# Own x is centred but not scaled before its transposes; 1/std multiplies the gate products as a row

## Chip, cores and metric

The kernel runs as one program on 8 cores of one Trainium2 chip (two dies of four cores). Each core does its share of the tokens on its own; nothing is exchanged between cores. The time is device microseconds of the slowest core.

## What is computed

```python
xn = layernorm(x)                       # x: 2 batches x 2048 tokens x 512
qf, kf = xn @ Wq.T, xn @ Wk.T           # rank 64; one score matrix, all heads alike
attn = softmax(qf @ kf.T)
s = (attn @ (xn @ Wv.T)) @ Wo.T
g = silu((silu(xn @ w_gate.T) * (xn @ w_up.T)) @ w_down.T)     # hidden 2048
out = x + s * g
```

## The kernel before

**Tiling.** A core owns 512 of its batch's 2048 tokens (4 tiles of 128) and sees the other 1536 (12 tiles, 3 blocks of 512) for keys and values. The contraction over 512 is 4 chunks of 128 (`KD`); hidden 2048 is 16 chunks (`HC`). Every f32 operand is split into a high and a low part of a faster type, and a product of two such operands is three products, (high, high), (high, low), (low, high): `triple`, L344. ScalarE makes the high parts (L568), VectorE subtracts them from the whole (L707); in the listing these two lines stand for many stages, and the tile's name tells which.

**Order of the work.** TensorE runs: a warm-up of 8 products; the fold of Wv and Wo into one matrix, chunk by chunk (`fold_first` L357, 24 half products; `fold_part` L371 for chunks 1 and 2, 24 split products; `fold_whole_part` L350 for the last chunk, four unsplit f32 products); the 16 transposes of own x (`turn` L383), set between the third and fourth of the latter; then the first gate product (`first_gate` L439), up(0), and for each chunk c gate(c), up(c), down(c-1) (L513 to L516). Afterwards attention on values (`attend` L519) and the last product with the folded matrix.

**What runs beside the chunks** is a table, `BESIDE`, filled by hand with `put` (L52, L61 to L88): it names for each stage the chunk and the part (GATE, UP, DOWN, REST) after which ScalarE and VectorE take it, and between which products TensorE does. The stages are the statistics of the other tiles (`stats`), the splitting of the other blocks of x (`split_x`, xr in the trace), the query (`own`), the keys (`keys`, `keys_split`), the scores, their maximum, subtraction, exponentials, and the splits of p and xn. Each engine runs its list strictly in order, and waits on semaphores.

**Own x.** VectorE takes statistics of the four tiles, aggregates, forms 1/std from ScalarE's square root by a Newton step (`own_deviation` L742), and normalises (`normalize` L752: subtract the mean, multiply by 1/std). TensorE turns the normalised tiles; ScalarE copies the turned x as the high part, VectorE makes the low part (L580, L761). Gate, up and query products all read that. The other 12 tiles get 1/std from POOL (`other_deviations` L327) and are normalised late (`norm` in the table).

**Gate and up.** ScalarE applies SiLU straight from the gate's bank (L672), VectorE multiplies with the up bank (L918). gate(c) waits for the SiLU of c-1, up(c) for the multiplication of c-1, since each has one bank.

**Loads.** SP issues nearly all of them in one order (L275 to L300): fold chunks 0 to 2, the four own x tiles, fold chunk 3, then gate and up weights of chunk 0, query and key weights, down weights, and the other blocks; each later weight load waits until its buffer is free.

Of the kernel before, what the change touches and what calls it, by code (L numbers as in the profile page):

```python
# [45 lines left out]
WARM_UP = 8  # L46
GATE, UP, DOWN, REST = range(4)
# [6 lines left out]
def put(stage, indices, *places):  # L54
# [6 lines left out]
put("stats", range(TT, TILES), (0, GATE), (0, DOWN), (2, UP), (2, DOWN), (3, DOWN), (4, GATE))  # L61
put("load_x", [3], (2, UP))
put("split_x", range(KD), (0, DOWN), (1, GATE))
put("own", [0], (1, UP))
put("split_x", range(KD, KD + 2), (1, DOWN))
put("split_x", range(2 * KD, 3 * KD), (3, GATE), (3, UP))
put("sum_wk", [0], (0, UP))
put("centre_wk", [0], (0, DOWN))
put("store_fold", range(1, KD), (0, DOWN), (1, GATE))
put("guess", [1], (4, UP))  # L70
put("keys", [1], (2, GATE))
put("keys_split", [1], (2, UP))
put("split_x", range(KD + 2, 2 * KD), (2, GATE))
put("keys", [2], (3, GATE))
put("keys_split", [2], (3, UP))
put("keys", [3], (4, GATE))
put("keys_split", [3], (4, UP))
put("scores", range(TILES), (5, GATE), (5, UP), (5, DOWN), (6, GATE), (6, UP), (6, DOWN), (7, GATE), (7, UP))
put("find_max", [0], (7, REST))
put("shift", range(TILES), (8, UP), (9, GATE), (9, UP), (10, GATE), (11, GATE), (12, GATE), (13, GATE), (14, GATE))  # L80
put("norm", range(TT, TILES), (4, DOWN), (6, DOWN), (7, UP), (8, UP), (8, DOWN), (9, DOWN), (10, DOWN), (12, UP),
    (13, DOWN), (14, UP), (14, DOWN), (15, GATE))
EXP_AT = 11
# [4 lines left out]
put("split_xn", range(XN_BESIDE), *[(c, GATE) for c in range(8, HC)])  # L88


def build_program():
# [14 lines left out]
    with ExitStack() as ctx:  # L106
# [54 lines left out]
        p_sum = sb("p_sum", [P, N], F32, after_scores)  # L161
        after_scores.close()
# [8 lines left out]
        run_max = sb("run_max", [P, N], F32)  # L171
# [8 lines left out]
        turned = sb("turned", [P, N], F32)  # L180
        max_row = sb("max_row", [P, N], F32)
        rinv = sb("rinv", [P, TT], F32)
# [12 lines left out]
        GATE_BANK = [0] + [B_GATE] * (HC - 1)  # L195
# [6 lines left out]
        wv_last_loaded = [sem(f"wv_last_loaded{i}") for i in range(2)]  # L202
# [5 lines left out]
        wvo_lo, wk_added = sem("wvo_lo"), sem("wk_added")  # L208
# [5 lines left out]
        xn_ready, xn_hi_ready, xn_lo_ready = sem("xn_ready"), sem("xn_hi_ready"), sem("xn_lo_ready")  # L214
# [43 lines left out]
        def _(sp):  # L258
# [23 lines left out]
            for i, half in enumerate(HALVES):  # L282
                sp.dma_start(fold_whole[:, KD - 1, WV, half], wvo[KD - 1, :, WV, half]).then_inc(wv_last_loaded[i], 16)
            load_gu(0)
# [26 lines left out]
        def _(pool):  # L311
# [14 lines left out]

            def other_deviations(_):  # L327
# [12 lines left out]
        @block.tensor  # L340
        def _(pe):
# [8 lines left out]
            def fold_whole_part(k):  # L350

                pe.wait_ge(wvo_loaded[KD - 1], 16)
                pe.wait_ge(wv_last_loaded[k // 2], 16)
                mm(ps[:, k, :], fold_whole[:, KD - 1, WV, k * P:(k + 1) * P], fold_whole[:, KD - 1, WO, :],  # L354
                   start=False, stop=True).then_inc(fold_done, 1)

            def fold_first(n, i):  # L357
# [5 lines left out]
                else:  # L363
                    pe.wait_ge(wvo_lo, 2 * n + i)
# [6 lines left out]
            def fold_part(j, i):  # L371

                a, b = SPLIT[-i]
                if i == 0:
                    pe.wait_ge(wo_hi_ready, j + 2)
                    pe.wait_ge(wv_hi_ready, j + 2)
                else:
                    pe.wait_ge(wvo_lo, 2 * j + 2 + i)
                for k in range(KD):
                    mm(ps[:, k, :], fold[a][:, j, WV, k * P:(k + 1) * P], fold[b][:, j, WO, :],  # L380
                       start=False, stop=False)

            def turn(t):  # L383

                pe.wait_ge(xn_ready, t + 1)
# [81 lines left out]
            def up(c):  # L467
                wait(pe, mul_done, c)
                for k in range(KD):
                    for i, (a, b) in enumerate(SPLIT):  # L470
# [4 lines left out]
                        last = mm(ps[:, B_UP, :], (gu_hi, gu_lo)[a][c % 2][:, 1, k, :], xt_own[:, b, k, :],  # L475
# [49 lines left out]
            pe.wait_ge(silu_done, HC)  # L525
# [40 lines left out]
        def _(act):  # L566
# [3 lines left out]
            def split_gu(c, part):  # L570
                act.wait_ge(gu_loaded[c % 2], 16 * (c // 2 + 1))
# [21 lines left out]
            def make_keys(n):  # L593
                act.wait_ge(keys_done, n)
                wait(act, k_sum_ready, n - 1)
# [6 lines left out]
            def make_own(_):  # L602
                act.wait_ge(own_done, 1)
                copy(qs[0:RANK, HI, :], ps[0:RANK, B_SIDE, :])
                copy(qs[RANK:P, HI, :], ps[0:RANK, B_SIDE, :])
                copy(keys[0:RANK, 0:N], ps[RANK:P, B_SIDE, :]).then_inc(own_hi, 1)

            def scores(j):
# [3 lines left out]
                if j < TT:  # L612
                    copy(p_whole[:, j, :], ps[:, B_SIDE + j % 2, :]).then_inc(s_copied, 1)
                else:

                    act.wait_ge(newton_done, NEWTON_STEPS)
                    nc.scalar.activation(p_whole[:, j, :], ps[:, B_SIDE + j % 2, :], ACT.Copy,
                                         scale=rstd[:, j:j + 1]).then_inc(s_copied, 1)
# [5 lines left out]
            def split_p(j):  # L624
                act.wait_ge(exp_done, j + 1)
                copy(p_hi[:, j, :], p_whole[:, j, :]).then_inc(p_hi_ready, 1)

            def split_xn(j):
                act.wait_ge(xn_ready, j + 1)
                copy(xn_hi[:, j, :], xn_whole[:, j, :]).then_inc(xn_hi_ready, 1)  # L630
# [5 lines left out]
            def store_fold(k):  # L636
# [4 lines left out]
                      "keys": make_keys, "keys_split": split_keys, "own": make_own, "scores": scores,  # L641
# [10 lines left out]
            for j in range(1, KD - 1):  # L652
                act.wait_ge(wvo_loaded[j], 16)
                copy(fold_hi[:, j, WO], fold_whole[:, j, WO]).then_inc(wo_hi_ready, 1)
            act.wait_ge(aggr_ready, TT)
            nc.scalar.activation(std[:], mv[:, 0:TT, 1], ACT.Sqrt, bias=eps_col[:, 0:1]).then_inc(std_ready, 1)
            store_fold(0)
            split_gu(0, GATE)
            split_gu(0, UP)
            for k in range(KD):  # L660
                turn(k)
            act.wait_ge(wqk_loaded, 16)
            copy(wqk_hi[:], wqk_whole[:]).then_inc(wqk_hi_ready, 1)
            act.wait_ge(wqk_hi_ready, 1)
            nc.scalar.activation(std[:, 0:1], ones_square[:, 0:1], ACT.Silu)
# [21 lines left out]
            for t in range(TT):  # L687
                nc.scalar.activation(g[:, t, :], ps[:, t, :], ACT.Silu).then_inc(g_ready, 1)
# [13 lines left out]
        def _(dve):  # L702
# [27 lines left out]
            def guess():  # L730
# [5 lines left out]
                link(ins)  # L736
                link(nc.vector.tensor_scalar(v, mv[:, TT:TILES, 1], EPS, None, ALU.add))
# [4 lines left out]
            def own_deviation():  # L742


                v, y, r = mv[:, 0:TT, 1], newton[:, 0:TT], rstd[:, 0:TT]
                dve.wait_ge(std_ready, 2)
                link(nc.vector.reciprocal(r, std[:]))
                link(nc.vector.scalar_tensor_tensor(y, r, -0.5, r, ALU.mult, ALU.mult))
                link(nc.vector.scalar_tensor_tensor(y, v, EPS, y, ALU.add, ALU.mult))
                link(nc.vector.scalar_tensor_tensor(r, y, 1.5, r, ALU.add, ALU.mult))  # L750

            def normalize(t):  # L752

                if t >= TT:
                    dve.wait_ge(newton_done, NEWTON_STEPS)
                nc.vector.tensor_scalar(xn_whole[:, t, :], xn_whole[:, t, :], mv[:, t, 0:1], rstd[:, t:t + 1],
                                        ALU.subtract, ALU.mult).then_inc(xn_ready, 1)
# [35 lines left out]
            def make_own(_):  # L793
                dve.wait_ge(own_hi, 1)
                rest(qs[0:RANK, LO, :], ps[0:RANK, B_SIDE, :], qs[0:RANK, HI, :])
                rest(qs[RANK:P, LO, :], ps[0:RANK, B_SIDE, :], qs[0:RANK, HI, :])
# [56 lines left out]
            def split_p(j):  # L853
# [8 lines left out]
                rest(p_lo[:, j, :], p_whole[:, j, :], p_hi[:, j, :]).then_inc(p_lo_ready, 1)  # L862

            def split_xn(j):
                dve.wait_ge(xn_hi_ready, j + 1)
                dve.wait_ge(xt_done, KD)
# [116 lines left out]
```

## Time and profile before

| | us |
|---|---|
| median of 3 runs (lowest to highest) | 228.12 (228.06 to 228.39) |
| the profiled execution | 228.1 |
| its span, slowest core (core 2) | 226.6 |
| spans of the eight cores | 225.2 to 226.6 |
| TensorE busy, core 2 | 220.1 (97%) |
| VectorE, ScalarE, POOL busy | 159.4, 113.9, 4.3 |

The span runs from a core's first to its last instruction; what lies around it is the rest of the execution's time. TensorE's busy time counts products one after the other, weight loads beside them. An f32 product shows as two instructions.

### The profile page before, as it was taken

The page shows a single profiled execution, that of the slowest core. Times are in us where ns is not written, and L with a number is a line of the kernel's source. Part 1 is how long each engine was busy: PE and PEld are TensorE (multiplying, and loading weights), DVE is VectorE, ACT ScalarE, POOL GpSimd, SP SyncE. Part 2 cuts the span into 40 slices and gives each one's busy share as a digit, 9 for nine tenths or more (in the row PEclk, how much of TensorE's full clock was granted, in tenths as well). Part 3 has the DMA queues.
Part 4 walks back from the last instruction along what each step waited for, and adds up shares of the span by engine and source line. Part 5 has one row for each costly group of instructions (what it writes and reads, how often), then busy time and mean ns, then how long its engine had stood idle before and what let it go on. Part 6 is the DMA issues. An engine that isn't in the chain of part 4 may idle for free.

```text
span 226.6 us, 3437 instructions; the slowest of 8 cores (225.2 to 226.6 us)
## 1 busy us (share of the span) xinstructions
PE 220.1 (97%) x986; PEld 181.9 (80%) x986; DVE 159.4 (70%) x297; ACT 113.9 (50%) x199; POOL 4.3 (2%) x20
## 2 busy tenths in 40 slices
PE   7699999999999999999999999999999999999994
PEld 7576888888888888888888888888888888888883
DVE  2485997986995957588986674988620899962255
ACT  4205887554664556563344288474316999302200
POOL 1000000000005000000000000000000000000000
PEclk9969999999999999999999999999999999999999
DMA  6999987795214030504404412422103900000013
GB/s 145 257 311 306 344 234 307 197 250 204 77 64 137 5 139 1 142 0 140 136 15 130 139 33 108 142 85 57 46 0 97 276 0 1 0 3 0 0 46 139
DMA packets 10193, 26.69 MB, mean 118 GB/s; under 512 B 960, under 2 KB 1984, under 8 KB 9536
## 3 DMA queue, kind: packets, MB, share of 16 engines
q1 hardware_dynamic: 9744, 25.17, 35.7%
q10 hardware_dynamic: 432, 1.31, 1.8%
q8 instruction: 8, 0.13, 0.2%
q14 instruction: 9, 0.07, 0.1%
HBM read 24.38 MB, written 2.10 MB: 117 GB/s over the span
## 4 chain that ended last, share of the span: by engine, by line
PE 94%; DMA 3%; DVE 0%; SPq 0%; ACT 0%; issue 0%; DVEq 0%; ACTq 0%
PE ps L347 43%; PE ps L475 19%; PE ps L521 19%; PE ps L380 3%; PE ps L426 3%; DMA fold_whole<-wvo 3%; PE ps L407 2%; PE ps L354 2%; PE ps L442 1%; PE ps L387 1%; SPq L276 0%; ACT fold_hi L568 0%; DVE g L945 0%; DVE x_res L948 0%; PE ps L395 0%
## 5 line engine op out<-in xcount | busy, mean ns | idle before, releaser
L475 PE MATMUL ps<-xt_own,gu_hi 128*128 128x512 f32 x128 | 39.5, 390 | 0.0
L347 PE MATMUL ps<-xt_own,gu_hi 128*128 128x512 f32 x120 | 36.9, 389 | 0.0
L707 DVE TENSOR_TENSOR gu_lo<-gu_whole,gu_hi 128x512 fp32r<-128x512 f32 x32 | 21.9, 687 | 13.1 <-ACT gu_hi L568 13.1
L475 PEld LDWEIGHTS ps<-xt_own,gu_hi 128*128 128x128 f32 x128 | 23.9, 188 | 5.0 <-issue 0.2
L568 ACT ACTIVATE gu_hi<-gu_whole 128x512 fp32r<-128x512 f32 x32 | 19.1, 624 | 14.9 <-DMA gu_whole<-wgu 14.9
L347 PEld LDWEIGHTS ps<-xt_own,gu_hi 128*128 128x128 f32 x120 | 22.5, 188 | 4.7
L475 PE MATMUL ps<-xt_own,gu_lo 128*128 128x512 f32 x64 | 24.9, 389 | 0.0
L347 PE MATMUL ps<-down_hi,gated_hi 128*128 128x512 f32 x64 | 24.9, 389 | 0.0
L347 PE MATMUL ps<-down_lo,gated_hi 128*128 128x512 f32 x64 | 24.9, 389 | 0.0
L347 PE MATMUL ps<-down_hi,gated_lo 128*128 128x512 f32 x64 | 24.9, 389 | 0.0
L521 PE MATMUL ps<-p_hi,xn_hi 128*128 128x512 f32 x64 | 24.9, 389 | 0.0
L521 PE MATMUL ps<-p_lo,xn_hi 128*128 128x512 f32 x64 | 24.9, 389 | 0.0
L521 PE MATMUL ps<-p_hi,xn_lo 128*128 128x512 f32 x64 | 24.9, 389 | 0.0
L347 PE MATMUL ps<-xt_own,gu_lo 128*128 128x512 f32 x60 | 23.4, 389 | 0.0
L568 ACT ACTIVATE gated_hi<-gated_whole 128x512 fp32r<-128x512 f32 x16 | 10.1, 631 | 17.2 <-DVE gated_whole L918 15.5
L860 DVE TENSOR_TENSOR p_sum<-p_sum,p_whole 128x512 f32<-128x512 f32 x15 | 10.3, 685 | 9.9 <-ACT p_whole L622 9.9
L672 ACT ACTIVATE silu<-ps 128x512 f32<-128x512 f32 x16 | 9.6, 598 | 10.1 <-PE ps L347 9.9
L475 PEld LDWEIGHTS ps<-xt_own,gu_lo 128*128 128x128 f32 x64 | 12.0, 188 | 2.5
L347 PEld LDWEIGHTS ps<-down_lo,gated_hi 128*128 128x128 f32 x64 | 12.0, 188 | 2.5
L521 PEld LDWEIGHTS ps<-p_lo,xn_hi 128*128 128x128 f32 x64 | 12.0, 188 | 2.5
L347 PEld LDWEIGHTS ps<-down_hi,gated_lo 128*128 128x128 f32 x64 | 12.0, 188 | 2.5
L521 PEld LDWEIGHTS ps<-p_hi,xn_lo 128*128 128x128 f32 x64 | 12.0, 188 | 2.5
(127 smaller groups left out, 375.4 us busy)
## 6 DMA issues: line engine op xcount, KB each, us to landing
gu_whole<-wgu SPq DMA_DIRECT2D x16, 512.0 KB, 4.9
down_whole<-wdown SPq DMA_DIRECT2D x16, 256.0 KB, 3.3
xn_whole<-x SPq DMA_DIRECT2D x3, 1024.0 KB, 11.2
xr_whole<-xt SPq DMA_DIRECT2D x2, 1024.0 KB, 17.4
fold_whole<-wvo SPq DMA_DIRECT2D x2, 512.0 KB, 7.5
xn_whole<-x SPq DMA_DIRECT2D x4, 256.0 KB, 9.2
fold_scratch<-fold_out SPq DMA_DIRECT2D x1, 1024.0 KB, 6.2
xr_whole<-xt ACTq DMA_DIRECT2D x1, 1024.0 KB, 8.1
```

The costliest lines, as they stand in the source:

```text
L347: ins = mm(dst, stat(a), mov(b), start=(first and i == 0), stop=(last and i == 2))
L354: mm(ps[:, k, :], fold_whole[:, KD - 1, WV, k * P:(k + 1) * P], fold_whole[:, KD - 1, WO, :], start=False, stop=True).then_inc(fold_done, 1)
L380: mm(ps[:, k, :], fold[a][:, j, WV, k * P:(k + 1) * P], fold[b][:, j, WO, :], start=False, stop=False)
L387: one = nc.tensor.transpose(ps[:, TURN_BANKS[k], t * P:(t + 1) * P], xn_whole[:, t, k * P:(k + 1) * P], ident[:])
L407: last = mm(ps[:, B_SIDE, :], wkk[:, k, :], (xr_hi, xr_lo)[b][n % 2][:, k, :], start=(k == 0 and b == HI), stop=(k == KD - 1 and b == LO))
L426: last = mm(ps[:, B_SIDE + j % 2, :], keys[:, j * P:(j + 1) * P], qs[:, h, :], start=(h == HI), stop=(h == LO))
L475: last = mm(ps[:, B_UP, :], (gu_hi, gu_lo)[a][c % 2][:, 1, k, :], xt_own[:, b, k, :], start=(k == 0 and i == 0), stop=(k == KD - 1 and i = ...
L521: last = mm(ps[:, B_AX + k, :], xn[a][:, j, k * P:(k + 1) * P], p[b][:, j, :], start=(j == 0 and i == 0), stop=(j == TILES - 1 and i == 2))
L568: return nc.scalar.activation(dst, src, ACT.Copy)
L672: nc.scalar.activation(silu[:, c % 2, :], ps[:, GATE_BANK[c], :], ACT.Silu).then_inc(silu_done, 1)
L707: return nc.vector.tensor_tensor(dst, whole, first.bitcast(F32), ALU.subtract)
L860: nc.vector.tensor_tensor(p_sum[:], p_sum[:], p_whole[:, j, :], ALU.add).then_inc(summed, 1)
```

## The change

Own x is only centred (POOL does tiles 0 and 1, VectorE 2 and 3) and turned; so the turned x lacks the factor 1/std. That factor, one number for each token, is laid out as a row over the 512 token columns (POOL copies the columns, VectorE transposes them over all partitions) and VectorE multiplies each gate product by it on its way out of the bank; SiLU then works in place on that. The up product keeps the factor out until the very end, where the SiLU of the down product takes it as a scale. The query is multiplied by the row too; the scores of own tiles take 1/std as a scale of the copy, as the others did before. The probabilities are multiplied by 1/std when they are split, so that the other tiles are only centred as well, in their split, and their twelve normalisations go. Fold chunk 3 is loaded ahead of x and split like the others, the second chunk (index 1) is now the one multiplied in f32 as it lands. The first gate and up weights load as two halves, up(0) gets a bank of its own, and the table of stages moves: most stages lie about one chunk later. In late chunks the split of the next gate weights goes ahead of the SiLU (`HIGH_FIRST`) or of the scaling (`LOW_FIRST`).

```diff
+HIGH_FIRST = (9, 11, 12, 13, 14,)
+LOW_FIRST = (9, 11, 13, 14,)
-put("stats", range(TT, TILES), (0, GATE), (0, DOWN), (2, UP), (2, DOWN), (3, DOWN), (4, GATE))
+put("stats", range(TT, TILES), (0, DOWN), (1, REST), (2, UP), (3, UP), (4, GATE), (4, REST))
-put("split_x", range(KD), (0, DOWN), (1, GATE))
-put("own", [0], (1, UP))
-put("sum_wk", [0], (0, UP))
+put("own_split", [0], (1, REST))
+put("load_x", [3], (3, GATE))
+put("sum_wk", [0], (1, GATE))
+put("split_x", range(KD), (0, REST), (0, REST))
+put("own", [0], (1, DOWN))
+put("keys", [1], (2, DOWN))
+put("split_x", range(KD, 2 * KD), (2, REST), (3, GATE))
+put("keys", [2], (3, DOWN))
+put("split_x", range(2 * KD, 3 * KD), (4, DOWN), (4, REST))
+put("keys", [3], (5, UP))
+put("scores", range(TILES), (6, UP), (6, DOWN), (7, GATE), (7, UP), (7, DOWN), (8, GATE), (8, UP), (8, DOWN))
...
-            for j in range(1, KD - 1):
+            for j in range(1, KD):
                 load_wvo(j)
             for t in range(TT):
                 sp.dma_start(xn_whole[:, t, :], x[t]).then_inc(x_loaded[t], 16)
-            sp.dma_start(fold_whole[:, KD - 1, WO], wvo[KD - 1, :, WO]).then_inc(wvo_loaded[KD - 1], 16)
...
-            load_gu(0)
+            for part in (GATE, UP):
+                sp.dma_start(gu_whole[0][:, part], wgu[0, :, part]).then_inc(gu_first_loaded[part], 16)
...
+            def last_wo_rest():
+                pool.wait_ge(wo_hi_ready, KD)
+                nc.gpsimd.tensor_tensor(fold_lo[:, KD - 1, WO], fold_whole[:, KD - 1, WO],
+                                        fold_hi[:, KD - 1, WO].bitcast(F32), ALU.subtract).then_inc(last_wo_lo, 1)
+
+            def centre(t):
+                pool.wait_ge(aggr_ready, t + 1)
+                nc.gpsimd.tensor_tensor(xn_whole[:, t, :], xn_whole[:, t, :], mv[:, t, 0:1].broadcast_to([P, DIM]),
+                                        ALU.subtract).then_inc(centred_pool, 1)
...
+            last_wo_rest()
+            for t in range(CENTRED_BY_POOL):
+                centre(t)
+            pool.wait_ge(aggr_ready, TT)
+            own_deviation()
+            lay_out_rstd()
             other_deviations(1)
...
+            def fold_second():
+                pe.wait_ge(wvo_loaded[1], 16)
+                for k in range(KD):
+                    mm(ps[:, k, :], fold_whole[:, 1, WV, k * P:(k + 1) * P], fold_whole[:, 1, WO, :],
+                       start=False, stop=False)
...
             def gate(c):
                 pe.wait_ge(gu_lo_ready, 2 * c + 1)
-                wait(pe, silu_done, c)
+                if GATE_BANK[c - 1] == B_GATE:
+                    pe.wait_ge(gate_scaled, c)
...
-            for j in range(1, KD - 1):
-                for i in range(3):
-                    fold_part(j, i)
-            for k in range(KD - 1):
-                fold_whole_part(k)
+            fold_second()
+            for i in range(3):
+                fold_split(2, i, range(KD))
+            for i in range(3):
+                fold_split(KD - 1, i, range(KD - 1))
             for t in range(TT):
                 turn(t)
-            fold_whole_part(KD - 1)
+            for i in range(3):
+                fold_split(KD - 1, i, [KD - 1])
...
             for c in range(HC):
+                if c in HIGH_FIRST:
+                    split_gu(c + 1, GATE)
                 beside(stages, (c, GATE))
-                act.wait_ge(gate_done, c + 1)
-                wait(act, mul_done, c - 1)
-                nc.scalar.activation(silu[:, c % 2, :], ps[:, GATE_BANK[c], :], ACT.Silu).then_inc(silu_done, 1)
-                if 0 < c < HC - 1:
+                act.wait_ge(gate_scaled, c + 1)
+                nc.scalar.activation(silu[:, c % 2, :], silu[:, c % 2, :], ACT.Silu).then_inc(silu_done, 1)
+                if 0 < c < HC - 1 and c not in HIGH_FIRST:
                     split_gu(c + 1, GATE)
...
+            def scale_gate(c):
+
+                dve.wait_ge(gate_done, c + 1)
+                dve.wait_ge(rstd_row_ready, 1)
+                wait(dve, mul_done, c - 1)
+                nc.vector.tensor_tensor(silu[:, c % 2, :], ps[:, GATE_BANK[c], :], rstd_row[:], ALU.mult
+                                        ).then_inc(gate_scaled, 1)
...
             for c in range(HC):
+                if c in LOW_FIRST:
+                    split_gu(c + 1, GATE)
                 beside(stages, (c, GATE))
-                if 0 < c < HC - 1:
+                scale_gate(c)
+                if c == 0:
+                    split_gu(1, UP)
+                elif c < HC - 1 and c not in LOW_FIRST:
                     split_gu(c + 1, GATE)
```

## Rows read from the trace of the kernel before

**Rows 1.** Spans and mean granted clock, the two slowest cores.
```profile
core 2: 226.6 us, clock 0.992
...
core 7: 226.1 us, clock 1.000
```

**Rows 2.** Windows of core 2: length; busy us (instructions) of PE, PEld, DVE, ACT, POOL; clock; DMA.
```profile
60.00:70.00 10.00, 10.00 (x45) 8.28 (x45) 9.62 (x29) 4.75 (x8) 1.81 (x5) 1.00 0.26 79
```

**Rows 3.** Chain that ended last, core 2, in order of time: start, us, what.
```profile
1.96 7.01 DMA fold_whole<-wvo
...
9.05 0.64 ACT fold_hi L568
9.69 0.24 issue
9.93 7.32 PE ps L380 x24
17.25 2.58 PE ps L354 x6
19.82 1.75 PE ps L387 x16
21.57 0.86 PE ps L354 x2
22.43 2.78 PE ps L442 x12
...
43.68 2.72 PE ps L475 x12
```

**Rows 4.** The same chain up to 60 us, core 0 (first line) and core 7.
```profile
10.01 5.72 PE ps L380 x24
...
21.91 2.76 PE ps L442 x12
```

**Rows 5.** Core 2's window with the low clock; core 7's wait before the same product.
```profile
12.50:15.00 2.50, 2.50 (x7) 1.93 (x7) 2.50 (x7) 0.00 (x0) 0.00 (x0) 0.55 1.03 317
...
9.94 0.93 PE L380 MATMUL ps<-fold_hi 128*128 128x512 f32 x3 [1.89 <-ACT fold_hi L568]
```

**Rows 6.** DMA issues of core 2 in time, then count, KB each, us to landing.
```profile
6.28 1.27 SPq L283 DMA_DIRECT2D fold_whole<-wvo  x2
...
10.92 0.57 SPq L289 DMA_DIRECT2D xr_whole<-xt  x1
...
fold_whole<-wvo SPq DMA_DIRECT2D x2, 128.0 KB, 9.5
...
xr_whole<-xt SPq DMA_DIRECT2D x1, 1024.0 KB, 17.5
```

**Rows 7.** Timeline of core 2: statistics, aggregate and normalisation of x.
```profile
14.39 0.16 DVE L876 BATCH_NORM_AGGREGATE mv<-stats 128x2 f32<-128x6 f32 x1
14.55 0.69 DVE L728 BATCH_NORM_STATS2 stats<-xn_whole 128x6 f32<-128x512 f32 x1
...
17.13 1.92 DVE L756 TENSOR_SCALAR xn_whole<-xn_whole,mv,rstd 128x512 f32<-128x512 f32 x4
```

**Rows 8.** Timeline of POOL, core 2.
```profile
1.64 0.29 POOL L316 TENSOR_SCALAR_AFFINE_SELECT ident<-ident 128x128 f32<-128x128 f32 x1 [0.20 <-POOL ident L314]
```

**Rows 9.** Timeline of core 2: VectorE back to back; ScalarE's SiLU and the split behind it.
```profile
37.75 1.38 DVE L707 TENSOR_TENSOR qs<-ps,qs 64x512 fp32r<-64x512 f32 x2 [1.54 <-ACT keys L568]
...
49.14 0.69 DVE L918 TENSOR_TENSOR gated_whole<-ps,silu 128x512 f32<-128x512 f32 x1
49.75 0.68 DVE L707 TENSOR_TENSOR gu_lo<-gu_whole,gu_hi 128x512 fp32r<-128x512 f32 x1
50.35 0.69 DVE L707 TENSOR_TENSOR down_lo<-down_whole,down_hi 128x512 fp32r<-128x512 f32 x1
...
55.77 0.60 ACT L672 ACTIVATE silu<-ps 128x512 f32<-128x512 f32 x1
56.27 0.62 ACT L568 ACTIVATE gu_hi<-gu_whole 128x512 fp32r<-128x512 f32 x1
```

More of the change, by code:

```diff
@@ L87 @@
 XN_BESIDE = 8
-put("split_xn", range(XN_BESIDE), *[(c, GATE) for c in range(8, HC)])
+put("split_xn", range(XN_BESIDE), (7, GATE), (8, GATE), (9, GATE), (10, GATE), (10, DOWN), (11, GATE), (12, REST), (14, DOWN))
 def build_program():
@@ L201, in build_program @@
         x_loaded = [sem(f"x_loaded{t}") for t in range(TT + BLOCKS - 1)]
-        wv_last_loaded = [sem(f"wv_last_loaded{i}") for i in range(2)]
+        gu_first_loaded = [sem(f"gu_first_loaded{i}") for i in range(2)]
         wqk_loaded = sem("wqk_loaded")
@@ L348, in triple @@
                 return ins
[L350 to L355, printed above, removed]
             def fold_first(n, i):
@@ L369, in fold_first, with fold_split @@
                            start=(o == 0 and i == 0), stop=False)
-            def fold_part(j, i):
+            def fold_second():
[3 more added lines that the diff above has]
+                       start=False, stop=False)
+            def fold_split(j, i, blocks):
                 a, b = SPLIT[-i]
                 if i == 0:
-                    pe.wait_ge(wo_hi_ready, j + 2)
-                    pe.wait_ge(wv_hi_ready, j + 2)
-                else:
[L378 to L381, printed above, removed]
+                    pe.wait_ge(wo_hi_ready, j + 1)
+                    pe.wait_ge(wv_hi_ready, j + 1)
+                elif a == LO:
+                    pe.wait_ge(wv_lo, j - 1)
+                elif j < KD - 1:
+                    pe.wait_ge(wo_lo, 1)
+                else:
+                    pe.wait_ge(last_wo_lo, 1)
+                for k in blocks:
+                    last = mm(ps[:, k, :], fold[a][:, j, WV, k * P:(k + 1) * P], fold[b][:, j, WO, :],
+                              start=False, stop=(j == KD - 1 and i == 2))
+                    if j == KD - 1 and i == 2:
+                        last.then_inc(fold_done, 1)
             def turn(t):
-                pe.wait_ge(xn_ready, t + 1)
+                if t < CENTRED_BY_POOL:
+                    pe.wait_ge(centred_pool, t + 1)
+                else:
+                    pe.wait_ge(centred_dve, t - CENTRED_BY_POOL + 1)
                 for k in range(KD):
@@ L467, in up @@
             def up(c):
-                wait(pe, mul_done, c)
+                if c == 0:
+                    pe.wait_ge(fold_copied, 2)
+                elif UP_BANK[c - 1] == B_UP:
+                    pe.wait_ge(mul_done, c)
                 for k in range(KD):
@@ L570, in split_gu @@
             def split_gu(c, part):
-                act.wait_ge(gu_loaded[c % 2], 16 * (c // 2 + 1))
+                if c == 0:
+                    act.wait_ge(gu_first_loaded[part], 16)
+                else:
+                    act.wait_ge(gu_loaded[c % 2], 16 * ((c + 1) // 2))
                 copy(gu_hi[c % 2][:, part], gu_whole[c % 2][:, part]).then_inc(gu_hi_ready, 1)
@@ L594, in make_keys @@
                 act.wait_ge(keys_done, n)
-                wait(act, k_sum_ready, n - 1)
+                if n == 1:
+                    act.wait_ge(own_lo, 1)
+                else:
+                    act.wait_ge(k_sum_ready, n - 1)
                 copy(k_low[:], ps[RANK:P, B_SIDE, :]).then_inc(k_low_ready, 1)
@@ L640, in _ @@
             stages = {"load_x": load_x, "split_x": split_x, "centre_wk": centre_wk, "store_fold": store_fold,
-                      "keys": make_keys, "keys_split": split_keys, "own": make_own, "scores": scores,
+                      "keys": make_keys, "keys_split": split_keys, "own_split": split_own, "scores": scores,
                       "exp": exponentials, "split_p": split_p, "split_xn": split_xn}
@@ L876, in aggregate @@
                 nc.vector.bn_aggr(mv[:, t, :], stats[:, t, :]).then_inc(aggr_ready, 1)
-            def fold_rests(j):
-                for w, hi_ready in ((WV, wv_hi_ready), (WO, wo_hi_ready)):
-                    dve.wait_ge(hi_ready, j + 2)
-                    rest(fold_lo[:, j, w], fold_whole[:, j, w], fold_hi[:, j, w]).then_inc(wvo_lo, 1)
             for i, cols in enumerate(HALVES):
```

182 lines of the change are left out of this document (109 added, 73 removed).

## The prediction

> **What bounds the kernel now.** I read the spans of the cores first: the metric is the slowest core, and core 2 (226.6 us) and core 7 (226.1) are the last ones [rows 1]. The profiled execution took 228.1 us, so 1.5 us lie around core 2's span; the median of the runs shown is 228.12, and the sum below needs no correction for it. Next the busy time by stretch: TensorE is busy for 10.00 of the ten microseconds from 60 us on, and VectorE comes near it there, 9.62 [rows 2]. Time is therefore lost or won on TensorE before its first gate product, or by a wait that the change brings into a stream without one. The chain of waits of core 2 shows the beginning: the second chunk of the folded weights lands at 8.97, ScalarE splits it, TensorE starts at 9.93 and first reaches a gate product at 22.43 [rows 3]. Between lie 24 split products, 4 f32 products (each shown as two) and 16 transposes, without a gap. The 24 took 7.32 us there and 5.72 on core 0; core 7, whose last chunk landed late, came to the gate product at 21.91 [rows 4]. The 1.6 us between cores 2 and 0 are the clock: core 2 was granted 0.55 between 12.5 and 15 us (near the lower level, 1.2 of 2.4 GHz), after TensorE had stood idle before the 9.93. Core 7 stood 1.89 us before the same product, as long within a hundredth, and its mean clock over the span is 1.000 [rows 1, 5]: such a pause decides nothing alone.
>
> **Start of the fold.** TensorE's work up to the gate product keeps its size: still 24 split products, 4 f32 ones, 16 transposes. What changes is who is waited for. The second chunk goes in as it landed, so ScalarE's split is off the path: 8.97 + 0.08 + 0.24 (the two small gaps in the chain) = 9.29 instead of 9.93. At full clock the work takes 5.72 + 2.58 + 1.75 + 0.86 = 10.9 us [rows 3, 4], so TensorE alone would reach the gate product at 20.2: 2.2 us earlier on core 2, 1.7 on core 7.
>
> **Can x keep up?** The last fold chunk now loads ahead of x. The second chunk landed at 8.97, the last piece of the fourth near 6.9 + 9.5 = 16.4 [rows 3, 6]: 2 MB (third chunk, x, fourth chunk) in 7.4 us. In the new order the fourth chunk (0.5 MB) should land near 12.7 and the four x tiles near 13.6, 14.5, 15.5 and 16.4. TensorE wants the tiles after four f32 products (0.86 each), twelve split ones (2.72) and nine (2.05): from 9.29 + 3.43 + 2.72 + 2.05 = 17.5 on. The last tile needs statistics 0.69, its aggregate 0.16 to 0.25, and centring 0.48 (1.92 for four) [rows 7], behind tile 2's centring: about 18.7. Then 0.44 for its transposes and 0.68 for three products: 19.8, still ahead of TensorE's own 20.2. The reciprocal, the Newton steps and the row are wanted only by the first scaling, at 25 us.
>
> **POOL's part** has no row of its size; POOL stood idle there before. Three 128x512 subtractions are new (the last rest of the fold, tiles 0 and 1). Bounds: VectorE's 0.69 for that shape below; above, twice four times the 0.29 of POOL's 128x128 select, for the second input: 2.3 us [rows 8]. I take 1.2, nearest to four times 0.29. The rest of the fold, possible from 13.4, is wanted at 16.8: covered even at 2.3. Tile 0 then is ready near 16.1 and tile 1 near 17.3; wanted at 17.5 and 17.9. At 2.3 tile 1 would be ready at 20.1, and with three tiles to turn and three products to go the gate product would come at 22.1. Between 20.2 and 22.1 I take **20.5**, near the end to which 1.2 is nearest: 1.9 us gained on core 2, 1.4 on core 7. The Trainium skill (SBUF — State Buffer, "SBUF: two separate sides") speaks against this part: GpSimd and a VectorE operation on two SBUF inputs or in a two-port mode lock each other out of a shared port for a whole instruction. At 1.2 us each it would put tile 2's centring behind POOL's second one, to 17.3, and the gate product at 20.6, without the lock at 20.2; the sum moves by 0.1 us, as TensorE waits for VectorE later. No run here shows it.
>
> **The load that moves onto VectorE.** Twelve normalisations go (0.48 us each, late and hidden); sixteen scalings of the gate product come. Back to back, VectorE starts a 128x512 operation every 0.605 us though each lasts 0.69 [rows 9]. ScalarE's SiLU now stands behind the scaling, and in chunks 1 to 4 the split of the next gate weights stands behind the SiLU. So VectorE, which needs that split, waits: 0.8 (scaling and signal) + 0.5 (SiLU to next start) + 0.62 + 0.1 (signal) = 2.0 us after the scaling's start, of which 1.4 are idle [rows 9]. The next gate product, 5.44 us after the last one ends, wants scaling and rest after 2.7: the bank itself costs nothing.
>
> What does cost is the queue. SP's and ScalarE's DMAs for the other blocks hardly move: the first of them was issued at 10.92 and landed 17.5 us later, at 28.4 [rows 6], behind the same bytes as in the new order. Walking VectorE's new queue from the first product: turning rests until 22.5, the row's sum and transposition, gate rests 24.8, scaling 25.4, product with SiLU 26.9, then down rest, two statistics, gated rest; the first split of the next block starts at 30.0, after its landing. From there to the start of the last split of the third block, which the third key product (now inside chunk 5's up) waits for, are 56 steps: 56 x 0.605 = 33.9, plus 4 x 1.4 behind the SiLU, 0.25 behind ScalarE's copies of the scaled query, 0.3 since the query's three rests start 0.69 apart, and 0.7 for the last one to end: it is ready at **70.8**. TensorE, from 20.5, has the gate and up products of chunks 0 and 1, the down product of chunk 0, the query's and the small sum (2.78 + 5 x 2.72 and a little: 16.5), three chunks of three times 2.72, two key products of eight (1.81) [rows 3], a gate and three quarters of an up (4.76): it asks at 69.9. So it waits **0.9** in all; some 0.2 of it may already fall at the query's product, whose weights' rest ends near 33.7 and is wanted near 33.5, and what is paid early is not paid again.
>
> Queued behind the key wait on TensorE are the rest of up and chunk 4's down; VectorE itself is past its splits by then, so it does not spread. Later chunks have 8.16 us for some nine operations and one wait, 7 us; so the later scores, shifts and exponentials stay covered, as do 0.1 us more per scaled ScalarE copy. ScalarE's DMA of the third block starts some 4 us later, behind the first keys, and is wanted some 6 us after it lands. The extra issue on SP (gate weights in two halves) lies ahead of queued bytes. Up(0) in its own bank removes a wait that the trace doesn't have. These cost nothing; without their cover, the scaled copies would add 0.1 us each, and the third block what it lands late at the key wait.
>
> **Sum on core 2:** 226.6 - 1.9 + 0.9 = 225.6, and 225.6 + 1.5 = **227.1 us**. Core 7 gives 226.1 - 1.4 + 0.9, the same.
>
> **Rivals.**
> - *Nothing is given back.* VectorE's 56 steps need only take 0.9 of their 40.8 us less, or TensorE reach the gate later. Then 226.6 - 1.9 = 224.7, or 226.2 us; with the gate at 20.2, 225.9. For it: VectorE's idle pieces are as I sized them, not measured. Against: 9.62 of 10 busy already.
> - *All given back.* The waits reach 1.9: 228.1. For it: a step longer by 0.018 us, well inside 0.605 to 0.69, is enough over 56 of them.
> - *Clock stays as it was.* A core still drops, for 1.6 us, after its shorter pause (8.05 to 9.29). The gate is at 22.1, the key wait vanishes as TensorE is late anyway: 226.6 - 0.3, 227.8 us.
> - *VectorE decides, and it is slower.* Without the overlap of starts (0.69 each) the queue is 56 x 0.085 = 4.8 us longer and the key wait 5.7; the point from which it decides is a wait of 1.9. Half of that bound gives a wait of 3.3: 226.6 - 1.9 + 3.3 = 228.0, 229.5 us. For it: waits on other engines break the overlap, and more of them come. Against: most of its inputs are ready long before.
> - *POOL is slow, and VectorE's centring stands while it subtracts.* At 2.3 us each, tile 1 is centred at 20.1, tile 2 after it, tile 3 by 22.2 (statistics between), the gate product at 23.4, and VectorE's queue as late: 226.6 + 1.0 + 0.9 = 228.5, 230.0 us. It decides from 1.9 us per centring on. For it: two inputs. Against: no row. It is the rule of the Trainium skill named above at the upper bound.
>
> **How the numbers follow.** Forecast 0.46, nothing given back 0.20, all given back 0.08, clock 0.08, VectorE decides 0.12, POOL 0.06. A measurement of this kernel tells about 0.2%, 0.46 us, from no change; so faster 0.66 (the first two), the same 0.16 (the next two), slower 0.18. The range reaches from 225.7 (gate at 20.2, no wait) to 228.9 (a key wait of 2.7), leaving out POOL and the upper part of the slower queue. The cases that are faster by themselves span 225.7 to 227.6.
>
> **What would show it.** Right: TensorE starting f32 products within 0.3 us of the second chunk's landing; the first gate product near 20.5 on the slow cores; no granted clock under 0.9 after 10 us; a wait of TensorE on VectorE's rest of xr in chunk 5, near 1 us, and little else. Wrong: transposes standing for centred tiles, POOL subtractions over 1.9 us, a wait in every chunk for the gate's rest or the scaling, or VectorE's queue more than 2 us late at the key product.

## The result, and the profile after

The change made the kernel slower: the ratio of its time to that of the kernel before is 1.0152 [1.0104, 1.0199], 231.17 to 232.91 us against 227.74 to 228.99. In most executions of the changed kernel and of its variants one or more pairs of cores ran at a granted clock near 0.88, with spans near 246 us; those cores are left out everywhere below, and beside a ratio, where executions without such cores give one, stands the mean span of all the other cores of a kernel's executions, with 1.96 standard errors (cores taken as independent).

By that measure the kernel before takes 225.8 ± 0.1 us (118 cores) and the changed one 228.6 ± 0.45 (34 cores, 225.8 to 231.4; before 224.5 to 227.0). The time is that of the slowest core, so with the wider spread the 2.9 us at the mean become 3.5 by the ratio. The spans of the profiled execution, to set against [rows 1]:

```profile
core 2: 229.1 us, clock 1.000
core 3: 227.7 us, clock 1.000
...
core 6: 225.8 us, clock 1.000
core 7: 229.1 us, clock 1.000
```

The mean of these four, 227.9, lies 0.7 us under that of all 34, so their traces show less than the whole loss.

**Up to the first gate product** little was gained. Its first record starts at 21.26, 20.68, 19.75 and 22.12 us on cores 2, 3, 6 and 7, 20.95 at the mean. Taken in the same way from the timelines of before, the eight cores stand at 20.73 to 22.08, 21.15 at the mean, core 2 the last. TensorE on core 2 (timeline: start, duration, instruction, in brackets the idle time before it and who ended it):

```profile
8.88 3.67 PE L411 MATMUL ps<-fold_whole 128*128 128x512 f32 x8 [0.95 <-DMA fold_whole<-wvo]
...
17.28 0.63 PE L439 MATMUL ps<-ident,xn_whole 128*128 128x128 f32 x4
18.28 1.06 PE L439 MATMUL ps<-ident,xn_whole 128*128 128x128 f32 x8 [0.37 <-POOL xn_whole L342]
20.04 0.63 PE L439 MATMUL ps<-ident,xn_whole 128*128 128x128 f32 x4 [0.70 <-DVE xn_whole L815]
...
21.26 0.47 PE L494 MATMUL ps<-xt_own,gu_hi 128*128 128x512 f32 x1
```

The f32 products start 1.05 us earlier than the second chunk did before (9.93, [rows 3]), but the transposes stand 1.07 us for centred tiles. Why VectorE and POOL were late on core 2:

```profile
13.23 1.28 POOL L337 TENSOR_TENSOR fold_lo<-fold_whole,fold_hi 128x512 fp32r<-128x512 f32 x1 [11.29 <-ACT fold_hi L625]
13.46 1.60 DVE L776 TENSOR_TENSOR fold_lo<-fold_whole,fold_hi 128x512 fp32r<-128x512 f32 x1
14.98 0.68 DVE L797 BATCH_NORM_STATS2 stats<-xn_whole 128x6 f32<-128x512 f32 x1
...
16.10 2.04 POOL L342 TENSOR_TENSOR xn_whole<-xn_whole,mv 128x512 f32<-128x512 f32 x2 [1.58 <-DVE mv L965]
...
19.41 0.49 DVE L815 TENSOR_SCALAR xn_whole<-xn_whole,mv 128x512 f32<-128x512 f32 x1
```

and the same two rests on core 6:

```profile
12.28 0.69 DVE L776 TENSOR_TENSOR fold_lo<-fold_whole,fold_hi 128x512 fp32r<-128x512 f32 x1
12.52 1.61 POOL L337 TENSOR_TENSOR fold_lo<-fold_whole,fold_hi 128x512 fp32r<-128x512 f32 x1 [10.58 <-ACT fold_hi L625]
```

Whichever of the two starts second ends 0.55 us (VectorE) or 1.16 us (POOL) after the first one has ended. On core 2 POOL was first, and VectorE's whole chain of statistics came 0.9 us late; on core 6 VectorE was first, POOL's rest came late instead, and no transpose waited. VectorE's rest also started 1.2 us later on core 2 than on core 6, as the last two chunks of the fold landed later there.

What the order is worth shows in the profiled executions of all kernels with this start (50 cores, those of experiments below included). POOL's rest was first on 26 of them, VectorE's on 24; the f32 products began at 9.2 us at the mean of either group, the first gate product at 21.19 and at 20.32. That is 0.87 us wherever POOL is first, 0.45 at the mean of all.

**Behind the first gate product** the time was lost: from its first record to the end 206.05 to 207.84 us, 206.97 at the mean, against 204.4 to 204.6 before. Where, is seen by setting the same points of two timelines side by side (us from the first gate product until TensorE goes on after the down product of a chunk; the two kernels have done the same products at these points; the last two lines are of experiments below):

```
after down product of chunk      1      7      8     10     14     15
before, core 7               26.92  86.76  94.92 111.24 143.88 149.32
changed, core 6              26.95  87.83  96.29 112.75 145.39 150.88
changed, core 7              26.97  88.34  96.80 113.30 146.24 151.79
changed, core 2              27.06  89.34  97.80 114.28 147.17 152.72
three steps moved, core 5    26.98  87.14  95.30 112.08 144.75 150.19
ninth run, core 0            26.96  86.80  94.96 111.28 143.92 149.36
```

Up to chunk 1, with the query's product, nothing is lost. Between chunks 1 and 7 go 1.0 to 2.4 us, then 0.3 at chunk 8, 0.14 to 0.18 up to 10, up to 0.3 by the end of 14 and 0.1 behind it. The first piece, in the waits of TensorE on core 2 (what waited, for what, us in total, times, longest):

```profile
PE ps L459 <- DVE xr_lo L776: 1.7, 1, 1.7
...
PE ps L391 <- DVE gu_lo L776: 0.2, 1, 0.2
```

It is the third key product, as foreseen: 0.75, 1.25, 1.32 and 1.72 us on cores 6, 7, 3 and 2. (The second line is gate product 4.) This view counts the time in which no record runs; as records of products overlap, 0.39 us long at a pitch of 0.23, and the first ones behind a wait come slower, the 0.75 us of core 6 are the 1.04 that it loses in the table. What sets the cores apart is chunk 3 (timeline of core 2):

```profile
48.98 0.39 SPq L272 DMA_DIRECT2D gu_whole<-wgu  x1
49.12 0.34 ACTq L645 DMA_DIRECT2D xr_whole<-xt  x1
...
56.98 1.15 ACT L625 ACTIVATE gu_hi<-gu_whole 128x512 fp32r<-128x512 f32 x2 [1.30 <-DMA gu_whole<-wgu]
...
57.72 0.69 DVE L776 TENSOR_TENSOR gu_lo<-gu_whole,gu_hi 128x512 fp32r<-128x512 f32 x1 [2.76 <-ACT gu_hi L625]
```

ScalarE's load of the third block (1 MB) leaves 0.14 us behind SP's of the gate weights (0.5 MB); the weights land 8 us later, ScalarE and then VectorE stand for them. That idle time is 1.35 us on core 6, 1.88 on core 7, 1.93 on core 3, 2.76 on core 2: the order of their key waits.

The piece at chunk 8, in VectorE's timeline of core 7:

```profile
112.81 0.70 DVE L901 STREAM_TRANSPOSE turned<-run_max 128x512 f32<-128x512 f32 x1
...
116.29 0.71 DVE L918 STREAM_TRANSPOSE max_row<-whole_row 128x512 f32<-128x512 f32 x1
116.93 0.65 DVE L776 TENSOR_TENSOR gu_lo<-gu_whole,gu_hi 128x512 fp32r<-128x512 f32 x1
117.50 0.68 DVE L776 TENSOR_TENSOR xn_lo<-xn_whole,xn_hi 128x512 fp32r<-128x512 f32 x1
118.10 0.68 DVE L832 TENSOR_TENSOR silu<-ps,rstd_row 128x512 f32<-128x512 f32 x1
```

and in TensorE's, the first product behind it:

```profile
118.92 0.70 PE L391 MATMUL ps<-xt_own,gu_hi 128*128 128x512 f32 x2
```

Finding the maximum holds VectorE for 4.2 us, two rests follow, and the scaling of chunk 9 is done at 118.78; gate product 10 starts 0.14 us after that. Before, the maximum stood at the same point of chunk 7, but no scaling stood behind it: the SiLU took the bank by itself on ScalarE. At the end, likewise, two sums and two splits of p (163.10 to 165.7) stand ahead of the last scaling, with attention's first product as the last line (timeline of core 7):

```profile
164.97 0.75 DVE L945 SCALAR_TENSOR_TENSOR p_lo<-p_whole,rstd,p_hi 128x512 fp32r<-128x512 f32 x1
165.63 0.69 DVE L832 TENSOR_TENSOR silu<-ps,rstd_row 128x512 f32<-128x512 f32 x1
...
167.21 0.69 DVE L1009 TENSOR_TENSOR gated_whole<-ps,silu 128x512 f32<-128x512 f32 x1 [0.90 <-ACT silu L741]
...
168.36 0.47 PE L578 MATMUL ps<-p_hi,xn_hi 128*128 128x512 f32 x1
```

### The profile page after: what moved, and what is told of

Same layout as the page of the kernel before. It is cut to its first block, busy times and chain, and to the rows that moved or that the text cites. A ratio compares the mean times of both kernels' runs of the same rounds, so it can differ in the third digit from the quotient of the medians.

```text
span 247.0 us, 3470 instructions; the slowest of 8 cores (225.8 to 247.0 us)
## 1 busy us (share of the span) xinstructions
PE 240.5 (97%) x986; PEld 199.4 (81%) x986; DVE 166.4 (67%) x298; ACT 116.9 (47%) x199; POOL 10.8 (4%) x35
## 3 DMA queue, kind: packets, MB, share of 16 engines
q10 hardware_dynamic: 432, 1.31, 1.8%
## 4 chain that ended last, share of the span: by engine, by line
PE 90%; DMA 4%; DVE 2%; issue 2%; SPq 0%; DVEq 0%
PE ps L391 45%; PE ps L531 20%; PE ps L578 18%; DMA fold_whole<-wvo 4%; PE ps L478 3%; PE ps L459 3%; PE ps L494 1%; DVE stats L797 1%; DVE fold_hi L975 0%; SPq L286 0%; PE ps L427 0%; PE ps L439 0%; DVE xn_whole L815 0%; DVE mv L965 0%; DVE g L1036 0%
## 5 line engine op out<-in xcount | busy, mean ns | idle before, releaser
L531 PE MATMUL ps<-xt_own,gu_hi 128*128 128x512 f32 x128 | 44.1, 430 | 0.0
L391 PE MATMUL ps<-xt_own,gu_hi 128*128 128x512 f32 x120 | 41.5, 431 | 0.0
L531 PEld LDWEIGHTS ps<-xt_own,gu_hi 128*128 128x128 f32 x128 | 27.7, 216 | 5.6
L391 PEld LDWEIGHTS ps<-xt_own,gu_hi 128*128 128x128 f32 x120 | 25.8, 216 | 5.2
L531 PE MATMUL ps<-xt_own,gu_lo 128*128 128x512 f32 x64 | 27.5, 429 | 0.0
L391 PE MATMUL ps<-down_hi,gated_lo 128*128 128x512 f32 x64 | 27.2, 425 | 0.0
L391 PE MATMUL ps<-down_hi,gated_hi 128*128 128x512 f32 x64 | 27.2, 425 | 0.0
L391 PE MATMUL ps<-down_lo,gated_hi 128*128 128x512 f32 x64 | 27.2, 425 | 0.0
L741 ACT ACTIVATE silu<-silu 128x512 f32<-128x512 f32 x16 | 10.1, 631 | 34.8 <-DVE silu L832 34.8
L391 PE MATMUL ps<-xt_own,gu_lo 128*128 128x512 f32 x60 | 25.8, 430 | 0.0
L391 PEld LDWEIGHTS ps<-down_hi,gated_hi 128*128 128x128 f32 x64 | 13.6, 212 | 2.8
L889 DVE TENSOR_TENSOR run_max<-p_whole,run_max 128x512 f32<-128x512 f32 x15 | 10.4, 692 | 7.5 <-ACT p_whole L679 7.2
L679 ACT ACTIVATE p_whole<-ps,rstd 128x512 f32<-128x512 f32 x16 | 10.8, 684 | 9.7 <-PE ps L478 9.7
```

The source lines that it names most:

```text
L391: ins = mm(dst, stat(a), mov(b), start=(first and i == 0), stop=(last and i == 2))
L531: last = mm(ps[:, UP_BANK[c], :], (gu_hi, gu_lo)[a][c % 2][:, 1, k, :], xt_own[:, b, k, :], start=(k == 0 and i == 0), stop=(k == KD - 1 a ...
L741: nc.scalar.activation(silu[:, c % 2, :], silu[:, c % 2, :], ACT.Silu).then_inc(silu_done, 1)
L889: nc.vector.tensor_tensor(run_max[:], p_whole[:, j, :], run_max[:], ALU.max).then_inc(s_maxed, 1)
```

## The experiments

The first four take the waits one by one, then all three. Lines are of the changed kernel.

**Third keys later.**

```
-put("keys", [3], (5, UP))
-put("keys_split", [3], (5, UP))
-put("guess", [1], (5, DOWN))
+put("keys", [3], (5, DOWN))
+put("keys_split", [3], (5, DOWN))
+put("guess", [1], (5, REST))
```

> The third keys (products, sum and split) move from beside the up product of chunk 5 to beside the down product of chunk 5; the guess moves one place on. Theory W (the time is lost in single waits behind the first gate product, the largest of them the third key product's for its last xr rest, 0.8 to 1.7 us of idle TensorE on four cores of the changed kernel): that wait is gone, 1.3 us less on a core, and the ratio to the kernel before falls from 1.015 to about 1.009. Rival S (the start is the loss: the fold's order and POOL's centring vary from core to core and the slowest core decides): no change, 1.015. Rival D (scaling on VectorE lengthens every chunk): the wait only moves to the next product, 1.013 to 1.015.

Mean span 227.8 ± 0.4, 0.85 less. The key wait is gone on all six cores. Others remain, as in TensorE's waits on core 2 (us in total, times, longest):

```profile
PE ps L391 <- DVE gu_lo L776: 0.9, 1, 0.9
...
PE ps L578 <- DVE gated_whole L1009: 0.6, 1, 0.6
PE ps L478 <- ACT p_whole L679: 0.5, 1, 0.5
```

The last line, the third score product's, is 0.5 us on every core and comes with the edit, since the guess now stands ahead of chunk 6's scaling. The first does not: it is gate product 4, which runs ahead of the third keys in both kernels and waits for the rest of late weights, 0.2 to 0.9 us on four of these six cores (0.2 on one of four in the changed kernel). So W held for the key wait, and part of the gain went to the scores. Its size rests on the mean spans, 0.85 ± 0.6: from the first gate product to the end these six cores take 207.3 us at the mean, no less than the four of the changed kernel (207.0).

**Third block behind the gate weights.**

```
-put("load_x", [3], (3, GATE))
...
                 load_gu(c)
+                if c == 4:
+                    sp.wait_ge(keys_done, 1)
+                    sp.dma_start(xr_whole[1][:], xt[2]).then_inc(xr_loaded[1], 16)
```

> The load of the third xr block goes from ScalarE's queue (beside the gate product of chunk 3) to SP's, right behind the gate weights of chunk 4, with the same wait for the first key product. Theory W: the gate weights of chunk 4 come 0.5 to 1.4 us earlier, VectorE's idle time behind the SiLU of chunk 3 is 1.35 us on every core (1.35 to 2.76 in the changed kernel), the third key product waits 0.5 us less at the mean and 1.4 us less on the worst core; ratio 1.015 to about 1.012. Rivals S and D: no change of the time, 1.015, even if that idle time shrinks.

228.0 ± 0.3, 0.65 ± 0.55 less; VectorE's idle time in chunk 3 is 1.35 us on all eight cores, the key wait 0.7 to 1.4, 0.85 at the mean instead of 1.26. No core waits at gate product 4, where ten of the 18 profiled cores of the first, third and sixth runs, which keep ScalarE's load, wait 0.2 to 1.1 us. The collision of the two loads is shown, and by the mean spans it cost about what was expected; the stretch behind the first gate product is 207.1 us here, as the start of attention now waits 0.3 to 0.6 us on six cores.

**The late steps.**

```
-LOW_FIRST = (9, 11, 13, 14,)
+LOW_FIRST = (11, 13, 14,)
-put("split_p", range(EXP_BESIDE), (EXP_AT + 1, REST), (EXP_AT + 2, REST))
+put("split_p", [0, 1], (13, REST))
+put("split_p", [2], (14, REST))
+put("split_p", [3], (15, DOWN))
```

with xn's third split moved from (9, GATE) to (9, DOWN).

> Chunk 10's gate rest no longer stands ahead of chunk 9's scaling, the xn rest beside the gate product of chunk 9 moves to beside its down product, and of the first four splits of p one moves from chunk 13 to chunk 14's and one from chunk 14's end to beside the last down product, behind the last product with the SiLU. Theory W: gate product 10 and the start of attention don't wait for the scaling of their chunks; 0.4 us less at each, 0.8 in all, ratio 1.015 to about 1.0115. Rivals S and D: 1.015; and if the moved steps run late at their new places, attention's fourth tile waits instead, 1.015 to 1.017.

227.9 ± 0.5, 0.7 ± 0.7 less. Gate product 10 and the start of attention follow without a gap, gate product 11 now comes 0.3 us late; the key wait stays, 1.7 us on all four cores, and three of them wait 0.3 to 0.8 us at gate product 4.

**All three together.**

> The three edits together. Theory W: 1.3 + 0.3 (what the key product's move has not already taken) + 0.8 = 2.4 us less, ratio 1.015 to about 1.0045; from the first gate product to the end 204.5 to 205 us on a core, against 204.1 to 204.3 of the kernel before and 206.0 to 207.8 of the changed one. What then is left is the start (rival S): the first gate product began 0.5 us earlier at the mean of four cores, but varies by 2.4 us between them. Rival D: more than 205.5 us from gate product to end remain, ratio 1.010 or more.

226.45 ± 0.3, 2.2 ± 0.55 less: well clear of the noise, and near the sum of the three by themselves (0.85 + 0.65 + 0.7), though these are too rough for the match to say more. From the first gate product to the end the four cores take 205.35 to 205.72 us, against 207.0 in the changed kernel and 204.4 to 204.6 before (the expectation has 204.1 to 204.3 there). That is 0.4 to 0.7 above the upper end of what W expected: a part of the score wait is left, and the split moved to (9, DOWN) delays gate product 11, 0.3 us each. The spans of these four (from the list of cores) differ mostly by the start:

```profile
core 4: 225.8 us, clock 1.000
core 5: 225.1 us, clock 0.999
core 6: 225.2 us, clock 1.000
core 7: 227.2 us, clock 1.000
```

Core 7's gate product starts at 21.70, the others' at 19.69 to 20.08; its transposes wait for centred tiles, and there POOL was first at the two rests (TensorE's waits on core 7):

```profile
PE ps L443 <- DVE xn_whole L819: 0.7, 1, 0.7
PE ps L443 <- POOL xn_whole L346: 0.6, 2, 0.4
```

**Without the scaling.** `scale_gate` is left out, so that the gate lacks the factor 1/std; the SiLU reads the bank, and the next gate product waits for the SiLU:

```
-                act.wait_ge(gate_scaled, c + 1)
-                nc.scalar.activation(silu[:, c % 2, :], silu[:, c % 2, :], ACT.Silu)
+                act.wait_ge(gate_done, c + 1)
+                nc.scalar.activation(silu[:, c % 2, :], ps[:, GATE_BANK[c], :], ACT.Silu)
```

> The changed kernel without its gate scaling: ScalarE takes the SiLU straight from the gate product's bank, so that the output lacks the factor rstd on the gate; the 16 row products of VectorE are left out, everything else (the fold's order, centring, the query's scaling, the laid-out row) stays. Figures are mean spans of the cores at full clock: 225.7 for the kernel before, 228.6 for the changed one, 226.4 with the three moved steps. Theory W (VectorE's queue runs late because each scaling stands in it and the gate rest behind it idles for the SiLU): the three waits go with their cause, 226.4 to 226.7. Rival S (the loss is in the start): 228.3 to 228.6.

226.2 ± 0.3, ratio 1.0049 [1.0025, 1.0072]. The scalings cost 2.4 ± 0.55 us, about what moving three steps gives back. Five of eight cores have no key wait (the others 0.3 to 1.2), but three wait 0.8 to 1.2 us for the rest of late gate weights, which this kernel still loads beside the third block.

**Start.**

```
                 act.wait_ge(wvo_loaded[j], 16)
+                if j == KD - 1:
+                    act.wait_ge(wv_hi_ready, KD - 1)
+                    copy(fold_hi[:, j, WV], fold_whole[:, j, WV]).then_inc(wv_hi_ready, 1)
                 copy(fold_hi[:, j, WO], fold_whole[:, j, WO]).then_inc(wo_hi_ready, 1)
```

and VectorE's cast of that piece left out.

> One edit in the start of the changed kernel: ScalarE, idle there, makes the rounded copy of the last chunk's WV ahead of that of its WO, so that VectorE's two-input rest of WV no longer runs at the same time as POOL's two-input rest of WO. In the trace of the changed kernel and of the fourth run these two meet, and one of them takes 1.6 to 1.7 us instead of 0.69 and 1.3; where it is VectorE's, the statistics and the last centring come 1 us later and the transposes wait 1.1 to 1.3 us. Theory W with this addition: no rest over 0.75 us there, the transposes wait at most 0.4 us on any core, mean span 0.3 to 0.5 us less (228.1 to 228.3) and a smaller spread of the cores. Rival: the landing of the fold alone makes the spread, 228.6.

228.3 ± 0.4. The rests no longer hold each other up, as POOL's starts only 0.13 us before VectorE's has ended: 0.69 and 1.27 to 1.30 us on all eight cores, here in the timeline of core 0:

```profile
13.27 0.69 DVE L779 TENSOR_TENSOR fold_lo<-fold_whole,fold_hi 128x512 fp32r<-128x512 f32 x1 [0.23 <-ACT fold_hi L625]
...
13.83 1.29 POOL L337 TENSOR_TENSOR fold_lo<-fold_whole,fold_hi 128x512 fp32r<-128x512 f32 x1 [11.90 <-ACT fold_hi L625]
```

The transposes wait 0 to 0.46 us. The 0.3 us of mean span lie within its uncertainty; the first gate product still spreads from 20.11 to 21.89, and on the two latest cores no transpose waits: the fold itself came late there. The collision is shown; its price can't be told from this mean, and is taken from the two groups of cores above (0.45 us). The landing is a second source of spread.

**ScalarE's split ahead of its SiLU: a miss.** To the three moved steps (diff of the first three runs) were added:

```
-HIGH_FIRST = (9, 11, 12, 13, 14,)
-LOW_FIRST = (11, 13, 14,)
+HIGH_FIRST = (2, 3, 4, 5, 9, 10, 11, 12, 13, 14,)
+LOW_FIRST = (10, 11, 13, 14,)
```

with the guess between the third keys' sum and split.

> The three moved steps of the fourth run, and ScalarE's gate split ahead of its SiLU in chunks 2 to 5 and 10 too, VectorE's gate rest ahead of its scaling in chunk 10, the guess between the third keys' sum and their split. Theory W: VectorE's 1.35 us of idle time behind the SiLU go in chunks 2 to 5, the third score product's wait (0.3 us) and gate product 11's (0.4 us) go; from the first gate product to the end 204.3 to 204.6 us instead of 205.0 to 205.4, mean span 225.9 (226.4 in the fourth run). Rival: what is left over the kernel before lies in the products themselves or in the start, 226.4.

227.7 ± 0.5, ratio 1.0181 [1.0134, 1.0228]: 1.2 us more than without. ScalarE and VectorE on core 2 (timeline):

```profile
55.69 0.63 ACT L629 ACTIVATE gu_hi<-gu_whole 128x512 fp32r<-128x512 f32 x1 [5.46 <-DMA gu_whole<-wgu]
56.23 0.61 ACT L629 ACTIVATE keys<-k_sum 64x512 fp32r<-64x512 f32 x1
...
56.94 0.69 DVE L780 TENSOR_TENSOR keys<-k_sum,keys 64x512 fp32r<-64x512 f32 x1 [5.21 <-ACT keys L629]
```

ScalarE took up the split before the weights had landed, the keys' split behind it in its queue waited 5.5 us, VectorE 5.2 us for that, and the key product 3.0 us. The idle time behind the SiLU could not be had in this way: it covers the landing.

With the start of the sixth run as well:

> The seventh run's kernel with the sixth's start. Theory W: 225.5 at the mean, 0.2 us under the kernel before, ratio 0.998 to 1.000: what is then gained is the start alone (0.5 to 1 us), as after the first gate product both take the same. Rival: the spread of the landings keeps the start where it was, 225.9 and a ratio of 1.002.

227.6 ± 0.4, ratio 1.0143 [1.0112, 1.0175], for the same reason; the start alone did better, 20.37 at the mean of six cores against 20.89 in the seventh run.

**Without that step** (chunks 2 to 5 out of `HIGH_FIRST` again):

> The seventh run's kernel without its gate splits ahead of the SiLU in chunks 2 to 5, where ScalarE stood up to 5.5 us for gate weights that had not landed, with the keys' and xr's splits behind it; chunk 10's stays, as do the guess's place and the three moved steps. Theory W: the third key product no longer waits (1.6 to 3.0 us in the seventh run), the third score product and gate product 11 hardly do; from the first gate product to the end 204.8 to 205.0 us, mean span 225.8 to 226.0. Rival (a rest of about 1 us lies in VectorE's fuller queue wherever a step stands): 226.4 as in the fourth run.

226.05 ± 0.25. No key wait on any core; core 0 takes 204.52 us from the first gate product on, the same as before (last line of the table). The other cores lie at 204.6 to 206.9, with single waits of 0.2 to 0.4 us for scalings or for rests of weights on four of them; core 3, at 206.9, has three.

**Waits and start together**, and `CENTRED_BY_POOL = 3`:

> The kernel of the ninth run, with the sixth's start and three of the four tiles centred by POOL instead of two. Theory W: POOL ends its third subtraction 1.0 us after its second, at 17.9 to 18.9 us, where TensorE wants tile 2 at about 18.3; VectorE's last centring comes 0.58 us earlier; the transposes wait under 0.6 us, the first gate product starts at 20.3 at the mean of the cores (21.15 in the kernel before, 20.4 in the eighth run), mean span 225.2 to 225.4 against 225.7, and a ratio of 0.998 to 1.000. Rival: POOL's third subtraction is late on most cores and the start stays at 20.6, 225.7.

225.46 ± 0.13 against 225.8 ± 0.1 beside it, ratio 0.9999 [0.9978, 1.0019]. Five of six cores have no wait of a transpose, the sixth 0.37 us. POOL's three subtractions, and the transposes behind them in one piece (timeline of core 2):

```profile
14.84 3.04 POOL L346 TENSOR_TENSOR xn_whole<-xn_whole,mv 128x512 f32<-128x512 f32 x3
...
17.39 1.91 PE L443 MATMUL ps<-ident,xn_whole 128*128 128x128 f32 x16
...
20.03 0.47 PE L498 MATMUL ps<-xt_own,gu_hi 128*128 128x512 f32 x1
```

The first gate product starts at 20.23 at the mean, 0.9 us before that of the kernel before; 0.7 of it are given back behind it. By the slowest core no gain can be told.

## Why the prediction was wrong

The forecast was 227.1 with a range from 225.7 to 228.9, and 0.18 on slower; 231.17 to 232.91 were measured. By its steps:

- *Start of the fold.* Right in size: the f32 products started at 9.21 at the mean of the 50 cores against 9.29, and 10.9 us of work followed where no transpose waited (10.87 to 10.94 on cores 3, 6 and 7). They did not start so early everywhere: on core 7, at 11.25, because the first chunk's own products ran until then, on core 3, at 9.74, because the load came 0.29 us after these had ended.
- *Can x keep up, POOL's part.* The subtraction was sized right (1.02 us per centring, 1.28 for the rest, against 1.2). The step failed in where the lock bites. It was looked for at tile 2's centring and priced at 0.1 us, and there it showed in that size (0.55 to 0.65 us on 48 of the 50 cores, 0.49 without); but it bit at the two last rests of the fold, 0.9 us of VectorE's chain wherever POOL came first, and the first gate product came 0.87 us later for it. The Trainium skill (SBUF — State Buffer, "SBUF: two separate sides") says that the one that starts first gets the port pair that the two share for the whole instruction, and the other blocks; the two cores' rests above agree, each way round.
- *Sum on core 2.* The gain was counted from cores 2 and 7, the two latest. Five of the other six cores started their gate product at 20.73 to 21.06 before: their pauses before the second chunk were at most 0.9 us, and their 24 split products took 5.7 to 5.8 us, so no clock was there to win back. The profiled executions of all kernels with the changed start, 50 cores, give 20.8 at the mean, 0.4 us gained, not 1.4 to 1.9. Of the latter 0.3 lay in the points read: 22.43 and 21.91 are where the record ahead of the gate product ends, and its own starts at 22.08 and 21.56. (The lower end of the range is 225.9 by its own sum, not 225.7.)
- *The load that moves onto VectorE.* The walk was right in kind: steps 0.60 apart, 1.35 us idle behind the SiLU against 1.4, one wait in chunk 5, and 0.75 of it on the core whose weights came in time, against 0.9. The rest, up to 1.7, came from a step costed at nothing: ScalarE's load of the third block was judged by when its own data are wanted, not by what it meets on the way. The second run shows it.
- *Later chunks stay covered.* Failed. Nine operations and a wait in 8.16 us are an average; the scaling stands behind one step of 4.2 us in chunk 9 and four of p in chunk 15, and TensorE waits for the scaling. The third run's trace shows both waits gone, and its mean span 0.7 ± 0.7 us less.

So on the profiled cores 2.5 us were given back instead of 0.9, and 0.2 to 0.4 won instead of 1.4 to 1.9. The rival "VectorE decides" named the right engine and side, but not the mechanism: operations still overlap. That the clock would not fall behind the shorter pause was right on these four cores.

## What to carry to other kernels

Work that is moved onto an engine's queue must be walked at every place where a later product now waits for it, above all behind the longest steps in that queue; a mean share of a chunk says nothing about them. A load that is moved is costed by what it shares the way with, not only by when its own data are wanted. A gain read from the latest core belongs to that core: take it from each, since the slowest decides.

## What was not expected of the hardware

Two rests with two SBUF inputs each, one on VectorE and one on POOL, run one after the other: over the runs with the changed start VectorE's takes 0.69 us or 1.59 to 1.80, POOL's 1.60 to 1.84 or 1.26 to 1.31, by which of them starts second. VectorE's statistics, with one input, keep their 0.69 us beside POOL's centring.
